# Second attention: the mask of four units written into PSUM by ScalarE, and the lists of all engines ordered anew

## The edit

ScalarE copies the mask into the PSUM bank of units 4 to 7 (`place_mask`), and TensorE leaves out its mask matmul there. The lists of TensorE, ScalarE, VectorE and GpSimd are ordered anew from the middle of the second attention to the end. The diff, with the head of each list's part kept:

```diff
@@ -317,6 +317,7 @@
         mx_done = sem("mx_done")
         mb_done = sem("mb_done")
         mswap_done = sem("mswap_done")
+        mask_placed = sem("mask_placed")
         sswap_done = sem("sswap_done")
         sub_done = sem("sub_done")
         ex_done = sem("ex_done")
@@ -896,14 +897,17 @@
                 s, gp = u // GP1, u % GP1
                 n = [m for m in range(NPJ) if PROJ[m][1] == u][0]
                 e.wait_ge(tr_moved, n + 1)
-                if u >= 2:
-                    e.wait_ge(sT_done, u - 1)
-                elif u == 0:
-                    e.wait_ge(xa_res, NT)
+                o = 4 + u % 2
+                if u >= 4:
+                    e.wait_ge(mask_placed, u - 3)
                 else:
-                    e.wait_ge(lo2_done, 2)
-                o = 4 + u % 2
-                MM(bank(o)[:, 0:LQ], id16[:], mask16[:, 1 if s == 0 else 0, :], start=True, stop=False, skip_group_check=True)
+                    if u >= 2:
+                        e.wait_ge(sT_done, u - 1)
+                    elif u == 0:
+                        e.wait_ge(xa_res, NT)
+                    else:
+                        e.wait_ge(lo2_done, 2)
+                    MM(bank(o)[:, 0:LQ], id16[:], mask16[:, 1 if s == 0 else 0, :], start=True, stop=False, skip_group_check=True)
                 for q in range(NQB):
                     for part in range(2):
                         k0 = (NQB * s + q + 1 - part) * QB
@@ -1180,56 +1184,56 @@
             project(7)
             scores(3)
             project(8)
+            outputs(0)
+            values(2)
             turn_heads(6)
             project(9)
             turn_heads(7)
-            outputs(0)
             scores(4)
-            values(2)
             turn_heads(8)
             project(10)
             out1(0)
+            turn_heads(9)
             outputs(1)
-            turn_heads(9)
             scores(5)
-            outputs(2)
             scores(6)
             turn_heads(10)
+            outputs(2)
+            out1(1)
             outputs(3)
-            out1(1)
             scores(7)
             out1(2)
             outputs(4)
             out1(3)
             outputs(5)
             out1(4)
+            out1(5)
+            turn1(0)
             outputs(6)
-            turn1(0)
-            out1(5)
+            for n in range(0, 3):
+                up1(n)
+            outputs(7)
             out1(6)
-            up1(0)
-            outputs(7)
-            for n in range(1, 4):
-                up1(n)
             out1(7)
-            for n in range(4, 8):
+            up1(3)
+            pair_bias(2)
+            for n in range(4, 7):
                 up1(n)
             down1(0, 0, 2)
             turn1(1)
+            up1(7)
+            pair_bias(3)
             down1(0, 2, 4)
-            pair_bias(2)
-            pair_bias(3)
-            for n in range(0, 5):
+            for n in range(0, 3):
+                up1_last(n)
+            e.wait_ge(sT_done, NU)
+            down_bias(1)
+            for n in range(3, 8):
                 up1_last(n)
             down1(0, 4, 6)
-            up1_last(5)
-            up1_last(6)
-            e.wait_ge(sT_done, NU)
-            down_bias(1)
-            down1(0, 6, 8)
-            up1_last(7)
             down1(1, 0, 2)
             down1(1, 2, 4)
+            down1(0, 6, 8)
             down1(1, 4, 6)
             down1(1, 6, 8)
 
@@ -1349,6 +1353,11 @@
                 rows = ROWS[V_ORDER[i]]
                 e.wait_ge(vp_ready, i + 1)
                 act.copy(vals[0:rows, i, :], bank(2)[0:rows, :]).then_inc(vp_moved, 1)
+
+            def place_mask(u):
+
+                e.wait_ge(sT_done, u - 1)
+                act.copy(bank(4 + u % 2)[:, 0:LQ], mask16[:, 1 if u < GP1 else 0, :]).then_inc(mask_placed, 1)
 
             def swap(dst, src, u, done):
                 act.copy(dst[0:64, u % 2, :], src[64:P, u % 2, :])
@@ -1511,42 +1520,46 @@
             move_heads(5)
             exps(1)
             swap_sums(1)
+            exps(2)
+            move_outputs(0)
+            place_mask(4)
             move_heads(6)
+            swap_sums(2)
+            swap_max(3)
             move_heads(7)
-            exps(2)
-            swap_max(3)
-            swap_sums(2)
-            move_outputs(0)
-            move_values(2)
+            place_mask(5)
             exps(3)
             swap_max(4)
             move_heads(8)
             swap_sums(3)
+            place_mask(6)
             move_heads(9)
+            exps(4)
             move_outputs(1)
-            exps(4)
+            swap_sums(4)
+            move_values(2)
             move_outputs(2)
             swap_max(5)
-            swap_sums(4)
+            move_heads(10)
             swap_max(6)
-            move_heads(10)
+            place_mask(7)
             exps(5)
+            exps(6)
+            swap_sums(5)
             move_outputs(3)
-            swap_sums(5)
-            exps(6)
             swap_sums(6)
+            swap_max(7)
             move_outputs(4)
-            swap_max(7)
             move_outputs(5)
             exps(7)
             swap_sums(7)
             split_high(e, 1, 0)
             move_outputs(6)
-            gelus(0)
             move_outputs(7)
-            for n in range(1, 8):
+            for n in range(0, 7):
                 gelus(n)
             split_high(e, 1, 1)
+            gelus(7)
             for n in range(0, 4):
                 gelu_pair(n)
 
@@ -1885,36 +1898,35 @@
             denominators(0)
             reciprocals(0)
             rope(6)
+            turn_back(0)
+            denominators(1)
             rope(7)
-            denominators(1)
-            turn_back(0)
+            reciprocals(1)
             turn_max(3)
-            reciprocals(1)
+            denominators(2)
             rope(8)
-            denominators(2)
             turn_back(1)
             max_both(3)
+            rope(9)
+            reciprocals(2)
             turn_max(4)
-            reciprocals(2)
-            rope(9)
+            denominators(3)
+            turn_back(2)
             max_both(4)
-            turn_back(2)
-            denominators(3)
             rope(10)
             reciprocals(3)
+            denominators(4)
             turn_max(5)
-            denominators(4)
             turn_back(3)
+            reciprocals(4)
+            turn_max(6)
             max_both(5)
-            turn_max(6)
-            reciprocals(4)
+            turn_back(4)
+            max_both(6)
             ternary(6)
-            max_both(6)
-            turn_back(4)
             denominators(5)
-            ternary(7)
+            denominators(6)
             reciprocals(5)
-            denominators(6)
             turn_max(7)
             turn_back(5)
             reciprocals(6)
@@ -1922,22 +1934,22 @@
             after_out1(0)
             minus_max(e, dve, 7)
             turn_back(6)
+            denominators(7)
             ln_norm(e, 3, 0)
-            denominators(7)
             reciprocals(7)
             split_low(e, 1, 0)
             turn_back(7)
+            ternary(7)
             split_pair(e, 0, 0)
-            split_pair(e, 0, 1)
             after_out1(1)
             ln_norm(e, 3, 1)
+            split_pair(e, 0, 1)
+            split_low(e, 1, 1)
             split_pair(e, 0, 2)
-            split_low(e, 1, 1)
             split_pair(e, 0, 3)
-            for n in range(0, 3):
+            for n in range(0, 4):
                 split_pair(e, 1, n)
             after_down1(0)
-            split_pair(e, 1, 3)
             after_down1(1)
 
         @block.gpsimd
@@ -2048,33 +2060,33 @@
             rotate(5)
             minus_max(e, pool, 1)
             normalise(e, pool, 0)
+            minus_max(e, pool, 2)
+            sum_both(1)
             rotate(6)
             rotate(7)
-            sum_both(1)
-            minus_max(e, pool, 2)
             normalise(e, pool, 1)
+            sum_both(2)
             rotate(8)
-            sum_both(2)
             minus_max(e, pool, 3)
             normalise(e, pool, 2)
             rotate(9)
             minus_max(e, pool, 4)
             sum_both(3)
+            rotate(10)
             normalise(e, pool, 3)
-            rotate(10)
             sum_both(4)
+            normalise(e, pool, 4)
             minus_max(e, pool, 5)
-            normalise(e, pool, 4)
             minus_max(e, pool, 6)
             sum_both(5)
+            sum_both(6)
             normalise(e, pool, 5)
-            sum_both(6)
             normalise(e, pool, 6)
             ln_pow(e, 3, 0)
-            add_bias(0)
             sum_both(7)
             normalise(e, pool, 7)
             ln_pow(e, 3, 1)
+            add_bias(0)
 
 
 # ---- launch: lays the inputs out (transposes, column orders, rotated rows) and adds tables of the shapes alone ----
```

## The computation

```python
x = x + _L1_attn_ref(_layernorm(x), wq, wk, wv, wo)   # 32 heads, 8 KV heads, D = 64
x = x + _L1_ffn_ref(_layernorm(x), w1, b1, w2, b2)    # 256 -> 1024 -> 256
# in the attention
q = q * cos + _rotate_half(q) * sin                   # and the same for k
scores = einsum('bhqd,bhkd->bhqk', q, k) * scale
scores = where((abs(i - j) > 32) | (j > i), -inf, scores)
out = einsum('bhqk,bhkd->bhqd', softmax(scores), v).reshape(B, S, H * D) @ wo.T
# in the feed-forward block, w1_q and w2_q are ternary
h = gelu(x @ w1_q.T + b1, approximate=False)
out = h @ w2_q.T + b2
```

## Baseline

| | before |
|---|---|
| time, median of 3 | 188.62 us |
| the profiled execution's own time | 188.47 us |
| its span, slowest core | 186.7 us |
| TensorE matmul busy | 175.1 us (94%) |
| VectorE busy | 146.4 us (78%) |
| ScalarE busy | 106.6 us (57%) |
| GpSimd busy | 113.3 us (61%) |
| granted TensorE clock | 1.0 on the slowest core |

### One profiled run, no edit

How to read it: one execution, slowest core, us unless ns; L and a number is a source line. 1 busy time by engine, 2 the same in 40 slices (tenths; PEclk the granted TensorE clock), 3 DMA queues, 4 the chain that set the end, 5 groups by cost and what they waited for, 6 DMA issues and landing times.

```text
span 186.7 us, 4536 instructions; the slowest of 8 cores (186.0 to 186.7 us)
## 1 busy us (share of the span) xinstructions
PE 175.1 (94%) x1697; PEld 106.0 (57%) x1697; DVE 146.4 (78%) x305; ACT 106.6 (57%) x258; POOL 113.3 (61%) x129
## 2 busy tenths in 40 slices
PE   7989888999999998999999999999999999999793
PEld 2447642444544444445555555566546778798582
DVE  6679969987887877469789799558999969971663
ACT  2056765479898769877664832441506564555340
POOL 6468420089999999980543529898469856471100
PEclk9999999999999999999999999999999999999999
DMA  5659999998100000000000000222100121000001
GB/s 157 179 200 263 245 418 273 302 281 291 30 0 0 5 0 4 0 0 4 0 4 0 5 0 0 39 37 42 18 0 4 28 49 26 0 0 4 0 0 56
DMA packets 13684, 13.83 MB, mean 74 GB/s; under 512 B 5632, under 2 KB 12000, under 8 KB 13408
## 3 DMA queue, kind: packets, MB, share of 16 engines
q1 hardware_dynamic: 12960, 13.03, 24.3%
q10 hardware_dynamic: 704, 0.52, 1.2%
HBM read 12.24 MB, written 0.26 MB: 67 GB/s over the span
## 4 chain that ended last, share of the span: by engine, by line
PE 37%; POOL 26%; DVE 17%; issue 4%; ACT 1%; POOLq 0%; DVEq 0%
PE psum L828 9%; POOL work L1984 7%; POOL t L1982 7%; POOL t L1986 5%; PE psum L944 5%; PE psum L795 3%; PE psum L763 3%; PE psum L913 3%; DVE mneg L1560 3%; PE psum L931 3%; PE psum L750 2%; PE psum L882 2%; DVE mneg L1636 2%; POOL area L1991 2%; PE psum L704 2%
## 5 line engine op out<-in xcount | busy, mean ns | idle before, releaser
L1316 ACT ACTIVATE area<-psum 128x320 f32<-128x320 f32 (+1 forms) x96 | 42.2, 496 | 9.9 <-PE psum L750 8.5
L1636 DVE TENSOR_REDUCE mneg<-psum 128x1 f16<-128x1024 f32 x31 | 37.1, 1221 | 9.5 <-PE psum L704 9.4
L750 PE MATMUL psum<-area 128*128 128x320 f16 (+1 forms) x96 | 27.7, 330 | 0.7 <-ACT area L1316 0.4
L763 PE MATMUL psum<-area 128*32 128x160 f32 (+1 forms) x512 | 22.3, 292 | 0.1
L704 PE MATMUL psum<-area 128*128 128x512 f16 x62 | 18.5, 381 | 0.2 <-DVE mneg L1560 0.2
L1982 POOL TENSOR_SCALAR t<-area,thr 128x1408 f16<-128x1408 f32 (+2 forms) x4 | 12.2, 3038 | 10.2 <-DVE thr L1571 10.1
L763 PEld LDWEIGHTS psum<-area 128*32 128x32 f32 x512 | 12.7, 109 | 9.2 <-issue 5.9
L750 PEld LDWEIGHTS psum<-area 128*128 128x128 f16 x96 | 9.0, 97 | 15.6 <-ACT area L1316 8.2
L1999 POOL TENSOR_TENSOR area<-area 128x512 f32<-128x512 f32 (+1 forms) x11 | 14.0, 1271 | 5.4 <-DVE area L1693 4.2
L944 PE MATMUL psum<-wo_s,area 128*128 128x256 f32 x64 | 15.2, 382 | 0.0
L631 PE MATMUL psum<-warm 128*128 128x512 f16 x37 | 12.6, 476 | 1.1 <-POOL warm L1946 1.1
(11 more groups left out here) (158 smaller groups left out, 417.0 us busy)
## 6 DMA issues: line engine op xcount, KB each, us to landing
wq_s<-wq SPq DMA_DIRECT2D x1, 2048.0 KB, 11.4
area<-f1w SPq DMA_DIRECT2D x2, 1024.0 KB, 18.2
wo_s<-wo SPq DMA_DIRECT2D x1, 2048.0 KB, 23.1
area<-w SPq DMA_DIRECT2D x2, 704.0 KB, 5.6
area<-x_in SPq DMA_DIRECT2D x4, 256.0 KB, 7.0
area<-vals SPq DMA_DIRECT2D x32, 32.0 KB, 1.9
area<-w SPq DMA_DIRECT2D x1, 640.0 KB, 8.2
wk_s<-wk SPq DMA_DIRECT2D x1, 512.0 KB, 7.1
```

The costliest lines, as they stand in the source:

```text
L750: MM(bank(score_bank(step, part))[:, 0:heads * group_size(step)], KT[:, j, kt * P:(kt + 1) * P], q, start=True, stop=True).then_inc(st_rea ...
L763: last = MM(psum[QD * h:QD * h + QD, 7, 0:n], V0[:, kt, GJ[r][1], :], prob0[:, step % PR, h * n:(h + 1) * n], start=(kt == 0), stop=(kt == ...
L1316: act.activation(prob0[:, step % PR, part * n:(part + 1) * n], bank(score_bank(step, part))[:, 0:n], ACT.Exp, scale=float(D0) ** -0.5).the ...
L1636: dve.tensor_reduce(mneg[:, which:which + 1], psum[:, b:b + 2, :], AX.XY, ALU.max, negate=True).then_inc(max_done, 1)
```

## Expected

The prediction took TensorE's list to bound the kernel up to `out1(7)`, then a VectorE-paced tail of some 12.4 us. `out1(7)` ending 1.5 us later, less 0.4 in the tail, gave +1.1 us: 189.7 us, range 187.9 to 190.9.

## Timing with the edit

Change in run time: +3.3%.

| | before | after |
|---|---|---|
| time, median of 6 | 188.69 us | 195.5 us |
| the same, fast executions alone (5 and 4) | 188.62 us | 194.76 us |
| ratio of the times, 95% interval | | 1.0328 (1.0271 to 1.0386) |
| the profiled execution's own time | 188.47 us | 195.66 us |
| its span, slowest core | 186.7 us | 193.9 us |

What follows compares the result with a forecast made beforehand.

Steps and rivals of the forecast that it cites:

- The late copy and the wait: ScalarE's `move_values(2)` ends near 151.5 instead of 145.9; TensorE, ready near 158.5, waits at `outputs(4)` until about 162.4.
- the issuing: 14 transfers behind the value copy, 0.64 us each, take 9.0 us to issue; the last lands 1.9 us later.
- What follows the wait: TensorE from `outputs(4)` to the end of `out1(7)`: estimated 13.4 us, 14.4 before; `out1(7)` ends at 175.8.
- The tail: After `out1(7)`, VectorE sets the pace; without the 0.41 us residual before the last `split_pair`, it gives back 0.4 us.
- The gain that was to offset it: Freed mask matmuls, reordered VectorE list and shorter tail, alone worth 1.0 to 1.6 us.
- The masks: On TensorE's chain, four mask matmuls of 0.22 us each are taken away, 0.9 us; ScalarE has room for the copies.
- The lists: `ternary(7)` leaves the middle of VectorE's list and one `up1` goes behind `out1(7)`; no separate size for these moves.

## Afterwards

### Why the forecast had the right cause and less than a fifth of its size

The main cause of the 6.1 us (194.8 against 188.6) is one line of ScalarE's new list: the copy of the last tile's projected values stands behind the exponentials and the sum swap of unit 4. Its 14 small transfers then come too late for the first product that reads them, and TensorE comes out of that wait at half its clock. With that line alone put back early the changed kernel took 187.7 us; with that line alone moved late, the kernel before took 196.34 us. The forecast was 189.7 us with 190.9 as its upper end. Point by point:

- **The late copy and the wait: right.** The forecast had the copy end at 151.5, and it ended at 151.62. It had TensorE arrive at 158.5 and wait until 162.4; TensorE sat idle from 158.6 to 163.5. The missing 1.1 us is in the issuing: the forecast took 0.64 us a transfer, 9.0 for 14, from ten of the kernel before, and they took 10.44. Twelve of them did go out at the pace forecast, 0.63 to 0.65 us from one start to the next; one took 1.56 us and one 1.11. The last was issued at 161.5, and the landing takes 1.9 us from there.
- **What follows the wait: the step that failed.** The forecast priced the work from the product to the end of the last output projection at 13.4 us, taken from the kernel before, as if TensorE came out of an idle stretch at the rate at which it went in. It took 17.1 us (180.5 - 163.5) on the profiled core. After 4.9 idle microseconds the granted clock stood at 0.50, the 1.2 GHz level, until about 168.3; eight matmuls took 2.05 us instead of 1.05. From about 173.5 on this core had 0.81, a second loss. Six cores of the same execution never had it, and there the same work took 15.3 to 16.5 us, so most of the miss is the half clock. With zeros multiplied through the wait, the transfers just as late, the clock stayed at 1.0, that stretch took 13.6 to 13.7 us on all eight cores, close to the forecast, and the kernel took 192.19 us. By this the clock costs 2.6 us (194.8 - 192.19), both losses together, and the wait without the clock costs 4.5 us (192.19 - 187.7). The Trainium skill states it so ("TensorE: Matmul & The Clock Gate", Part 1: The HAM clock gate): 1.2 GHz is the array's default, and activity is what releases the gate. The filled wait agrees with it.
- **The tail: nearly right in the lists, lost to the clock.** It was to give back 0.4 us, down to 12.0. It took 12.1 us with the copy early (185.8 - 173.7), and as much on the six cores of the changed kernel that had the full clock, against 12.35 before. On the slowest core of the changed kernel it took 13.4 us, at a granted clock of 0.81.
- **The gain that was to offset it: too high.** 1.0 to 1.6 us were forecast for the freed matmuls and the new lists; the changed kernel with the early copy gains 0.7 us (188.43 - 187.7). The masks are worth what was forecast: with TensorE writing them again that kernel took 188.65 us, 0.95 more. The lists are worth nothing on top. In the trace with the early copy, the scores of unit 4 wait 0.84 us for ScalarE's copy of the queries that the list now turns just ahead of them, and the product of unit 4 starts at 160.03, no earlier than before (159.94); the time is gained only behind it. With TensorE writing the masks again the same wait was still 0.68 us, so ScalarE's mask copies are not what makes it. Which line of the lists does was not tried on its own.

The three misses on the slowest core add up: 1.1 us for the later start of the product, 3.7 for the work behind it and 1.4 for the tail make 195.9 us of the forecast's 189.7, against 195.66 us of that execution.

The stretch at 0.81 doesn't stand in every execution of the changed kernel. In two, 193.61 and 194.18 us, the cores' mean clock was 0.98 to 0.99; in the other four, 195.34 to 196.91 us, cores 2 and 3 had 0.96 to 0.97. In the profiled one it is worth 1.1 us, the distance of core 2 (193.9) from the slowest core that kept the full clock (192.8). Against the two executions without it the zeros in the wait give back 1.4 and 2.0 us (193.61 and 194.18 less 192.19), against the others 3.2 us and more, so the 2.6 us above hold a share of it. What sets it off was not isolated. The main cause doesn't hang on it: the two executions without it are still 5.0 and 5.6 us above the kernel before, and the kernel before with the late copy had no core below 0.98 in its profile and is 7.9 us slower (196.34 - 188.43).

### What to carry to other kernels

When a list is ordered anew, follow each step that feeds a queue of transfers, not only those that feed an engine: its true deadline lies before the reader by all the issuing (here 9 to 11 us for 14 transfers of 32 KB) and the landing (1.9 us), and a copy of 0.59 us on a half idle engine can hold 11 to 12 us of transfers behind it. In these two kernels a new wait of TensorE of some 5 us cost 1.4 to 1.5 times its length (7.9 us for 5.5 idle, 7.1 for 4.9), since the matmuls behind it ran at half the clock for about five microseconds more. The cheap test is to fill the wait with matmuls whose results are thrown away: what comes back is the clock's part, what stays is the wait's. And before a difference of a microsecond between two traces is put down to a build, compare all their cores: in one execution here the same product starts up to 1.6 us apart on different cores.

### What the runs showed of the hardware

- The 14 transfers took 8.8 to 10.5 us to issue on the eight cores of the kernel before, and 9.2 to 10.7 us on those of the changed kernel, so the difference is not one between kernels. Nearly all go out 0.64 us after the one ahead; single ones take longer (1.56 and 1.11 us on core 2 of the changed kernel, 2.18 us on core 4 of the kernel before). What holds those up stays open.
- ScalarE writes a 128x512 f16 mask into PSUM as f32 in 0.60 us, 2.7 times the 0.22 us that TensorE's matmul took of its chain. Moving four of them gained 0.95 us here, where ScalarE was busy 57% of the span and TensorE 94%.
- Cores 2 and 3 of one die were granted 0.81 for the last 20 us of the profiled execution, while cores 0 and 1 of the same die stood at 1.0. First the windows of core 0 and of core 2 (columns as above), then each core's span and mean clock:

```profile
180.00:190.00 10.00, 8.73 (x96) 7.45 (x94) 7.68 (x22) 3.98 (x13) 1.48 (x3) 1.00 0.00 0
180.00:190.00 10.00, 9.09 (x86) 7.52 (x86) 6.84 (x19) 3.94 (x12) 1.48 (x3) 0.81 0.00 0
...
core 0: 192.8 us, clock 0.982
core 1: 191.0 us, clock 0.991
core 2: 193.9 us, clock 0.963
core 3: 193.2 us, clock 0.963
```

The Trainium skill ("TensorE: Matmul & The Clock Gate", Part 1, Seeing it yourself) describes a third state at 13/16 of the clock that a peak-current limiter gives to a whole die. The level agrees with the 0.81 here. That a whole die gets it does not: in this trace two of its four cores kept the full clock. A low clock of some cores is not tied to the change: in two of the 19 executions of the kernel before that ran beside the experiments, cores 6 and 7 had a mean of 0.82, and the kernel took 209.2 us.
